# The second attention moved into the expert layer ahead of it, with its two weight products joined

**Profiler page.** How to read it: one execution, slowest core, us unless ns; L and a number is a source line. 1 busy time by engine, 2 the same in 40 slices (tenths; PEclk the granted TensorE clock), 3 DMA queues, 4 the chain that set the end, 5 groups by cost and what they waited for, 6 DMA issues and landing times. The chain is left out here.

```text
span 1232.8 us, 15264 instructions
## 1 busy us (share of the span) xinstructions
PE 957.1 (78%) x5115; PEld 660.6 (54%) x5115; DVE 750.1 (61%) x1190; ACT 470.8 (38%) x671; POOL 422.6 (34%) x360
## 2 busy tenths in 40 slices
PE   5888758779999999316881338989987758868997
PEld 2655525556666666105761217854445435546886
DVE  5677373967777777484137973357755467734444
ACT  2444323236666666112221214334431145524230
POOL 5344031146666666233121264010002041216631
PEclk9899677889999999757895658989998879988999
DMA  7000111337777665722110013000000120013000
GB/s 284 2 1 2 52 49 43 120 107 257 249 262 281 236 238 191 301 98 85 35 60 0 1 51 105 32 19 1 1 1 1 69 111 1 1 35 103 35 18 35
DMA packets 31982, 110.09 MB, mean 89 GB/s; under 512 B 4321, under 2 KB 4641, under 8 KB 28577
## 3 DMA queue, kind: packets, MB, share of 16 engines
q1 hardware_dynamic: 24384, 84.47, 19.0%
q0 software_dynamic: 7520, 24.65, 6.2%
HBM read 130.07 MB, written 16.78 MB: 119 GB/s over the span
## 5 line engine op out<-in xcount | busy, mean ns | idle before, releaser
L1035 POOL DMA_INDIRECT f_picks<-f_turn_xn,f_target x47 | 117.0, 2489 | 68.4 <-ACT f_turn_xn L975 68.1
L1337 PE MATMUL banks<-f_t_dn,f_z 128*128 128x512 f32 x188 | 88.5, 593 | 0.6 <-issue 0.6
L164 PE MATMUL banks<-ident,a_turn_xn 128*128 128x128 f32 x64 | 16.2, 413 | 76.4 <-DVE a_turn_xn L172 76.4
L106 POOL TENSOR_TENSOR a_ahead_var_eps<-mean_var,eps 128x1 f32<-128x1 f32 x32 | 6.3, 197 | 192.6 <-DVE mean_var L102 192.6
L1171 DVE TENSOR_TENSOR f_gu_lo<-f_t_gu,f_gu_hi 128x2048 fp32r<-128x2048 f32 x24 | 55.0, 2294 | 12.5 <-ACT f_gu_hi L961 11.6
L1029 POOL DMA_INDIRECT f_turn_xn<-f_xn_rows,f_token x47 | 47.5, 1011 | 40.6 <-DVE f_token L1165 17.9
L1171 DVE TENSOR_TENSOR f_xn_lo<-f_t_gu,f_xn_hi 128x2048 fp32r<-128x2048 f32 x23 | 52.7, 2292 | 12.2 <-ACT f_xn_hi L961 12.2
L164 PEld LDWEIGHTS banks<-ident,a_turn_xn 128*128 128x128 f32 x64 | 11.2, 209 | 81.9 <-DVE a_turn_xn L172 81.8
L2146 ACT ACTIVATE a_e<-banks 128x1024 f32<-128x1024 f32 x32 | 32.8, 1024 | 52.2 <-PE banks L2245 52.1
L961 ACT CAST f_gu_hi<-f_t_gu 128x2048 fp32r x24 | 45.7, 1906 | 9.1 <-DMA f_t_gu<-in_f_gu 6.4
L968 ACT ACTIVATE f_sil<-banks 128x256 f32<-128x256 f32 x47 | 18.1, 384 | 79.8 <-PE banks L244 79.8
(11 more groups left out here) (441 smaller groups left out, 2867.9 us busy)
## 6 DMA issues: line engine op xcount, KB each, us to landing
f_t_gu<-in_f_gu SPq DMA_DIRECT2D x47, 1024.0 KB
f_t_dn<-in_f_dn SPq DMA_DIRECT2D x47, 512.0 KB
f_t_gu<-f_picks SPq DMA_DIRECT2D x6, 1024.0 KB, 8.3
raw<-in_ctx_rows SPq DMA_DIRECT2D x4, 1024.0 KB, 5.0
f_xn_rows<-f_turn_xn SPq DMA_DIRECT2D x9, 256.0 KB, 2.3
x_res<-in_x SPq DMA_DIRECT2D x8, 256.0 KB, 6.0
a_ctx<-in_ctx SPq DMA_DIRECT2D x2, 1024.0 KB, 13.0
a_out_mask<-in_mask SPq DMA_DIRECT2D x1, 2048.0 KB, 15.8
```

Of the source, the lines that this page charges most:

```text
L164: mm = pe.transpose(self.core.psum[:, self.first_bank + b % 2, c * P:(c + 1) * P], self.xn[:, b % self.rows, c * P:(c + 1) * P], self.core ...
L1035: pool.indirect_dma_start(dram["f0_picks_flat"], bass.IndirectOffsetOnAxis(ap=target[:, t:t + 1], axis=0), t_y[:, t % F0_BUFS, :], None).t ...
L1337: mm = pe.matmul(ps[:, TY_BANK + t % 2, :], t_zt[:, t % 2, c, :], t_dn[:, t % F0_BUFS, c, :], start=c == 0, stop=c == F0_IC - 1)
```

**Starting point.**

| what | value |
| --- | --- |
| time before, median of 3 | 1229.75 us (1226.36 to 1233.53) |
| the profiled execution: its own time | 1234.57 us |
| its span in the profile | 1232.8 us |
| PE busy over the span | 957.1 us (78%) |
| VectorE (DVE) busy | 750.1 us (61%) |
| ScalarE (ACT) busy | 470.8 us (38%) |
| PE busy, and granted clock, 510 to 540 us | 0.00 of 30 us, 0.50 |
| DVE busy, 520 to 540 us | 19.13 of 20 us |
| PE busy, and granted clock, 600 to 620 us | 17.94 of 20 us, 0.71 |
| PE busy, and granted clock, 300 to 340 us | 39.79 of 40 us, 1.00 |

**Computes.**

```python
x = x + _L0_ffn_ref(_layernorm(x), ...)          # 16 experts, each row goes to 4, and a shared one
x = x + _L1_xattn_ref(_layernorm(x), ctx, ...)
x = x + _L1_ffn_ref(_layernorm(x), ...)

def _L0_ffn_ref(x, ...):
    ...
    out = jnp.einsum('eti,ehi->th', zw, Wd)      # weighted sum of the four picked experts
    out = out + jax.nn.silu(x @ Sg.T) * (x @ Su.T) @ Sd.T

def _L1_xattn_ref(text, features, Wq, bq, Wk, bk):   # one head; 8 batches of 128 rows, 128 keys each
    Q = jnp.einsum('btx,dx->btd', text, Wq) + bq
    K = jnp.einsum('bpx,dx->bpd', features, Wk) + bk
    scores = jnp.einsum('btd,bpd->btp', Q, K) * scale
    attn = jax.nn.softmax(scores, axis=-1)
    return jnp.einsum('btp,bpd->btd', attn, features)
```

**Change tried.** The third layer's attention no longer has a function or a barrier of its own. The product of the key weights with the query weights, and three small products with the biases, are made in the expert layer ahead of its tiles: two column groups before the shared expert's down product and two behind the routing's `tokens`, with the bias products. Behind the last tile PE makes the "keys" of all eight batches, already multiplied with that product, as 10 jobs of four products; the last job of each half makes one row. The blocks then follow one another, one step per block: VectorE adds a block's picks, norms the block before, and adds the attended rows of the one before that. All products of the attention are plain float32, without a split. The picks have 3 buffers in place of 5.

```diff
--- before.py
+++ after.py
+def second_norm(core, scope):
+    core.next = 1 - core.next
+    norm = Ahead(core, scope, "second")
+    core.next = 1 - core.next
+    return norm
...
-        picks = [t_gu[:, i, :, :] for i in range(F0_BUFS)] + [turned.xn[:, i:i + F0_TOPK, :] for i in (0, F0_TOPK)]
+        picks = [t_gu[:, i, :, :] for i in range(F0_BUFS)]
...
+                sp.dma_start(a_bias[:, :, :], dram["a1_bias"]).then_inc(a_bias_loaded, 16)
+                sp.wait_ge(gu_lo_ready, 1)
+                sp.dma_start(core.raw[:, 0, :], dram["a1_wk"]).then_inc(a_w_loaded[0], 16)
+                sp.wait_ge(dn_lo_ready, 1)
+                sp.dma_start(core.raw[:, 1, :], dram["a1_wq"]).then_inc(a_w_loaded[1], 16)
...
+                    if t == 2 * F0_BUFS:
+                        sp.wait_ge(a_joined_done, NC)
+                        sp.wait_ge(a_vec_done, 1)
+                        for h in range(HALVES):
+                            sp.dma_start(a_ct[:, h, :, :].rearrange("p c n -> p (c n)"), dram["ctx_turned"][h])\
+                              .then_inc(a_ct_loaded[h], 16)
                 load_dn(F0_TILES - 1)
                 core.prefetch(sp, "f0")
+                sp.wait_ge(t_gu_done, F0_TILES)
+                sp.dma_start(chunked(a_rows[1]), dram["ctx_rows"][1]).then_inc(a_rows_loaded[1], 16)
+                sp.wait_ge(t_y_done, F0_TILES)
+                sp.dma_start(chunked(a_rows[0]), dram["ctx_rows"][0]).then_inc(a_rows_loaded[0], 16)
...
+                def take_joined(c):
+                    act.wait_ge(a_joined_done, c + 1)
+                    act.copy(a_joined[:, c, :], ps[:, c, :]).then_inc(a_joined_ready, 1)
...
+                def take_keys(n):
+                    half, m = divmod(n, KEY_JOBS)
+                    act.wait_ge(a_keys_done, n + 1)
+                    bank = JOB_BANK + n % 2
+                    if m == NC:
+                        ins = act.activation(a_row[:, half * HT:(half + 1) * HT], ps[0:1, bank, :], ACT.Identity,
+                                             bias=a_vec[0:1, 2 * NC:], scale=1.0)
+                    else:
+                        if half == 1 and m == 0:
+                            for i in range(F0_BUFS):
+                                act.wait_ge(t_stored[i], 16 * len(range(i, F0_TILES, F0_BUFS)))
+                        ins = act.activation(a_keys(half, m), ps[:, bank, :], ACT.Identity,
+                                             bias=a_vec[:, NC + m:NC + m + 1], scale=a_scale)
+                    ins.then_inc(a_keys_ready, 1)
...
+                def exponentials(b):
+                    act.wait_ge(a_max_ready, b + 1)
+                    if b >= 2:
+                        act.wait_ge(a_e_turned, b - 1)
+                    act.activation(a_e[:, b % 2, :], ps[:, S_BANK, 0:P], ACT.Exp, bias=a_negmax[:, b:b + 1],
+                                   scale=1.0, accum_out=a_total[:, b:b + 1]).then_inc(a_exp_ready, 1)
...
+                act.wait_ge(y_done, B)
+                take_joined(0)
+                take_joined(1)
                 act.wait_ge(owner_ready, 3)
                 tile_gu_hi(0)
+                take_joined(2)
+                take_joined(3)
+                take_vec()
                 tile_gu_hi(1)
                 tile_x(0)
...
+                for n in range(HALVES * KEY_JOBS):
+                    take_keys(n)
+                for s in range(1, B + 2):
+                    if s >= 2:
+                        exponentials(s - 2)
+                        take_turned(s - 2)
+                    if s <= B:
+                        take_rows(s - 1)
...
-                ahead.pool(pool)
+                for s in range(B + 2):
+                    if s < B:
+                        ahead.scale(pool, s)
+                    if s >= 2:
+                        late.scale(pool, s - 2)
+                pool.wait_ge(late.rstd_ready, B)
...
+                def add_pick(b, k):
+                    if k:
+                        dve.wait_ge(picks_added, F0_TOPK * b + k)
+                    dve.scalar_tensor_tensor(out=core.x[:, b, :], in0=picks[b % len(picks)][:, k, :],
+                                             scalar=weight[:, b, k:k + 1], in1=core.x[:, b, :],
+                                             op0=ALU.mult, op1=ALU.add).then_inc(picks_added, 1)
+                def rows(b):
+                    dve.wait_ge(ahead.rstd_ready, b + 1)
+                    if b == 0:
+                        dve.wait_ge(t_y_done, F0_TILES)
+                    if b >= 2:
+                        dve.wait_ge(a_turned, b - 1)
+                    dve.tensor_scalar(a_xn[:, b % 2, :], core.x[:, b, :], ahead.mean(b), ahead.rstd(b),
+                                      ALU.subtract, ALU.mult).then_inc(a_xn_ready, 1)
+                def maxima(b):
+                    dve.wait_ge(a_scores_done, b + 1)
+                    dve.tensor_reduce(a_negmax[:, b:b + 1], ps[:, S_BANK, 0:P], AX.X, ALU.max, negate=True)\
+                       .then_inc(a_max_ready, 1)
+                def add_attended(b):
+                    dve.wait_ge(a_exp_ready, b + 1)
+                    dve.reciprocal(a_inv[:, b:b + 1], a_total[:, b:b + 1]).then_inc(a_inv_ready, 1)
+                    dve.wait_ge(a_inv_ready, b + 1)
+                    dve.wait_ge(a_y_done, b + 1)
+                    dve.scalar_tensor_tensor(out=core.x[:, b, :], in0=ps[:, A_BANK + b % 2, :],
+                                             scalar=a_inv[:, b:b + 1], in1=core.x[:, b, :],
+                                             op0=ALU.mult, op1=ALU.add).then_inc(a_x_ready, 1)
+                    dve.wait_ge(a_x_ready, b + 1)
+                    late.dve(dve, b)
...
-                for b in range(B):
-                    dve.wait_ge(picks_loaded[b], 16)
-                    for k in range(F0_TOPK):
-                        if k:
-                            dve.wait_ge(picks_added, F0_TOPK * b + k)
-                        dve.scalar_tensor_tensor(out=core.x[:, b, :], in0=picks[b % len(picks)][:, k, :],
-                                                 scalar=weight[:, b, k:k + 1], in1=core.x[:, b, :],
-                                                 op0=ALU.mult, op1=ALU.add).then_inc(picks_added, 1)
-                    dve.wait_ge(picks_added, F0_TOPK * (b + 1))
-                    ahead.dve(dve, b)
+                for s in range(B + 2):
+                    if s < B:
+                        dve.wait_ge(picks_loaded[s], 16)
+                        add_pick(s, 0)
+                        add_pick(s, 1)
+                    if 1 <= s <= B:
+                        rows(s - 1)
+                    if s < B:
+                        add_pick(s, 2)
+                        add_pick(s, 3)
+                        dve.wait_ge(picks_added, F0_TOPK * (s + 1))
+                        ahead.dve(dve, s)
+                    if s >= 2:
+                        add_attended(s - 2)
+                    if 1 <= s <= B:
+                        maxima(s - 1)
...
+                    if t < 2:
+                        pe.wait_ge(a_joined_ready, 3 + t)
...
+                def join(c):
+                    pe.wait_ge(a_w_loaded[0], 16)
+                    pe.wait_ge(a_w_loaded[1], 16)
+                    pe.wait_ge(z_ready, F0_JOBS if c >= 2 else F0_JOBS - 1)
+                    for d in range(NC):
+                        mm = pe.matmul(ps[:, c, :], a_wk[:, d, c * P:(c + 1) * P], a_wq[:, d, :],
+                                       start=d == 0, stop=d == NC - 1)
+                    mm.then_inc(a_joined_done, 1)
...
+                def keys(n, c):
+                    half, m = divmod(n, KEY_JOBS)
+                    bank = JOB_BANK + n % 2
+                    if c == 0:
+                        if n == 0:
+                            pe.wait_ge(a_joined_ready, NC)
+                            pe.wait_ge(a_vec_ready, 2)
+                            pe.wait_ge(t_z_ready, F0_TILES)
+                        else:
+                            pe.wait_ge(a_keys_ready, n - 1)
+                        if m == 0:
+                            pe.wait_ge(a_ct_loaded[half], 16)
+                    if m == NC:
+                        mm = pe.matmul(ps[0:1, bank, :], a_vec[:, c:c + 1], a_ct[:, half, c, :],
+                                       start=c == 0, stop=c == NC - 1)
+                    else:
+                        mm = pe.matmul(ps[:, bank, :], a_joined[:, c, m * P:(m + 1) * P], a_ct[:, half, c, :],
+                                       start=c == 0, stop=c == NC - 1)
+                    if c == NC - 1:
+                        mm.then_inc(a_keys_done, 1)
+                def turn_rows(b):
+                    pe.wait_ge(a_xn_ready, b + 1)
+                    if b >= 2:
+                        pe.wait_ge(a_xt_ready, b - 1)
+                    for c in range(NC):
+                        mm = pe.transpose(ps[:, XT_BANK + b % 2, c * P:(c + 1) * P],
```

(278 more changed lines are left out.)

3 lines of the change are left out of this document (added).

**Predicted.** PE's keys were to bound the first scores, then VectorE the steps: tiles end near 515 us, keys 551, six steps 591, next layer 606 against 659.05. So 1229.75 - 53 = 1177 us, range 1162 to 1196 us.

**Effect.** The edit saved 3.3% of the run time.

| | before | changed |
| --- | --- | --- |
| median | 1231.64 us (1226.36 to 1246.58, 4 runs) | 1190.11 us (1184.24 to 1193.18, 4 runs) |
| span in the profile | 1232.8 us | 1182.5 us |
| last tile's product to the next layer's first row | 157.86 us | 93.45 us |
| routing's last product to the first tile's | 9.07 us | 21.89 us |

The ratio is 0.9671 (95% interval 0.9613 to 0.9729). The profiled execution of the changed kernel, 1184.24 us, is the fastest of its four; the others took 1189.36 to 1193.18 us at a mean granted clock of 0.874 to 0.879 (this one 0.889).

What follows compares the result with a forecast made beforehand.

Steps and rivals of the forecast that it cites:

- The keys bound the first scores, not the picks: Behind the last tile: PE's 40 key products, 34 to 39 us, not VectorE's picks, set when the first scores come.
- The price of a plain float32 product, at most 0.98 us: New attention products on PE: one plain float32 product of 512 columns costs at most 0.98 us.
- the strongest way to the other side: PE at 1.2 GHz through all new float32 products, every step's chain exposed: about +65 us, 1242 us; slower given 0.02.
- The tiles start 12 us later: Ahead of the expert tiles: new weight and bias products delay them 12 us; last product ends near 515, not 503 us.
- First scores near 551 us: After the tiles: the keys end near 551 us, and VectorE waits until then for the first scores.
- 6.7 us a step: Six more attention steps: VectorE sets the pace with picks, norm, addition and statistics, about 6.7 us each, 40 us in all.
- 15 us for the last two blocks and a barrier: End of attention, from 591 to near 606 us: a serial chain of scores, exponential and output, estimated at 13 us, plus barrier.
- the predicted 606: Start of the next layer after attention, forecast near 606 us against 659.05 us before, 53 us less.

**Why the prediction was right, and what it mis-sized.**

The prediction was that the kernel becomes faster, to 1177 us, by 53 us; measured were 1190.11 us, 41.5 us less by the medians and 50.3 us less between the two profiled spans. The measured time lies in the range of 1162 to 1196 us, toward its slow end.

**Main cause.** Before, 157.9 us passed from the last tile's product to the next layer's first row, and PE was idle for 44 us of them while picks were loaded and added; the changed kernel needs 93.5 us. In the trace of the kernel before, this is PE's first product of the attention:

```profile
547.12 1.97 PE L164 MATMUL banks<-ident,a_turn_xn 128*128 128x128 f32 x8 [43.97 <-DVE a_turn_xn L172]
```

Two parts of about the same size make the difference. With the same new arithmetic but the keys held back until the last pick was added, the stretch was 124.3 us and the kernel took 1219.25 us; letting only that wait go made it 89.9 us and 1182.29 us. So the keys' 34 us disappear under the picks. In the changed kernel itself, which mixes the adding of picks with the attention's steps, the overlap is worth 30.9 us. The other 33.6 us come with one barrier less, no splits and fewer products inside attention: without the overlap PE was busy for 63.0 of 77.9 us, where the old layer held it for 81.7 of 112.5 us. Both stretches by window (length, busy time of PE, PE's weight loads, VectorE, ScalarE, GpSimd, granted clock, share of DMA, GB/s), the old layer first:

```profile
546.50:659.00 112.50, 81.66 (x352) 65.67 (x352) 45.51 (x65) 31.64 (x49) 28.73 (x21) 0.79 0.15 54
...
566.60:644.50 77.90, 63.00 (x216) 31.31 (x216) 20.22 (x51) 18.54 (x43) 7.75 (x19) 0.94 0.00 1
```

How the 33.6 us divide between the joined weights, the missing splits, the barrier and the higher clock of the second stretch was not tried. The price of the change stands ahead of the tiles: 12.8 us more between the routing's last product and the first tile's. The kernel without overlap, with its stretch 33.6 us shorter, took only 15.7 us less than before (1.3%).

**Point by point.**

- *The keys bound the first scores, not the picks: right.* They took 34.9 us (34 to 39 were predicted). VectorE stood idle for 14.97 us before the maximum of the first scores, and with half of the keys put behind the first blocks' scores that maximum came 12.5 us sooner. The picks began 13.8 us behind the tiles, and not some 10 us as before; under the keys this cost nothing. In the changed kernel a load of context rows is issued ahead of the picks' loads; whether it delays them was not tried.
- *The price of a plain float32 product, at most 0.98 us: right.* In the series of keys it is 0.43 us for each of two records, 0.86 us, against 0.23 us from one float32r pass of the old layer to the next:

```profile
560.58 0.39 PE L243 MATMUL banks<-a_ct_lo,a_w_hi 128*128 128x512 f32 x1
...
560.81 0.39 PE L244 MATMUL banks<-a_ct_hi,a_w_lo 128*128 128x512 f32 x1
```

  By the Trainium skill, "FP8 and Floating Point Precision", section "TensorE Precision Notes", a true FP32 product makes four passes through the array; the ratio of 3.7 is close to that. What was named as the strongest way to the other side, PE at half clock through all the new products, did not come: the granted clock was 1.00 over the keys and over the eight weight products ahead of the tiles, and lower only in the one-column bias products and in the steps.
- *The tiles start 12 us later: mis-sized.* Their first product came 14.8 us later by the clock of the span and their last 16.0 us. Of the 14.8 us, 1.2 us lay already in the layers before, 0.8 us in the shared expert and the routing, and 12.8 us behind the routing. PE's new work there was 16 us, as predicted (15 to 18). What was missed is the order on ScalarE: the second tile's weight copy stood behind the bias results. With that copy put ahead of them the tiles began 3.2 us sooner (one trace).
- *First scores near 551 us: mis-sized.* The keys ended at 553.8 us, because the last tile ended 4.1 us later than forecast, and turning the rows, copying them and forming the scores put the first maximum 2.9 us behind that.
- *6.7 us a step: mis-sized.* The steps took 7.07 us. That VectorE alone sets the pace is not what the trace shows: in the longer steps it waits for PE, whose clock is then low. Three steps by window (columns as above):

```profile
556.70:564.30 7.60, 5.59 (x18) 3.78 (x17) 6.13 (x13) 1.31 (x4) 1.24 (x4) 0.59 0.36 105
571.80:578.40 6.60, 4.61 (x17) 3.23 (x17) 6.14 (x13) 1.31 (x4) 1.11 (x4) 0.75 0.28 94
578.40:585.70 7.30, 5.53 (x17) 3.75 (x17) 6.11 (x12) 1.31 (x4) 1.61 (x6) 0.52 0.25 95
```

  VectorE's work is the same 6.1 us in each; PE's grows from 4.6 to 5.6 us as the clock falls from 0.75 to 0.52 or 0.59, and the step with it. The other three steps fit: 7.50 us at a clock of 0.51, 6.90 us at 0.75 and 6.56 us at 0.74.
- *15 us for the last two blocks and a barrier: mis-sized the other way.* It was 11.4 us.

In sum the next layer began at 610.6 us instead of the predicted 606: the tiles' end, the way to the first scores and the six steps were 4.1, 1.6 and 2.4 us longer, and the end was 3.6 us shorter, so that part of the error cancelled by luck. Of the 13 us between the forecast and the median these terms are 4.6 us, less 1.9 us by which the layers behind became shorter in the trace. Another 4.8 us come from the start of the sum: the traced execution of the kernel before took 1234.57 us, and the sum began at the median of 1229.75 us. The last 5.9 us lie between the profiled execution of the changed kernel (1184.24 us) and the median of its executions, of which no trace shows where they lose time.

**What to carry to other kernels.**

Look for a stretch in which the busiest engine waits for loads and another engine's additions, and put work there that depends on neither: here 34 us of products disappeared under the picks when one wait was taken away. Moving work ahead is paid for where it lands, so read the order on every engine there, not only on the one that does the work. Before mixing two phases step by step, see what stands ahead of the first step: with all keys ahead of it the mixed order was 3.6 us longer than one phase after the other, with half of the keys ahead 4.3 us shorter (one trace each).

**What was not expected of the hardware.**

A product with one column is far from free: the 64 records of the bias products took 8.77 us, 0.137 us each, where a record of 512 columns takes 0.43 us in the keys. Their weight loads were busy for 8.99 of 9.05 us. The 0.137 us are a mean over two clocks: at a granted clock of 1.00 a record came every 0.10 us (20 in 2.00 us), at 0.50 every 0.20 us (12 in 2.40 us). By the Trainium skill, "TensorE: Matmul & The Clock Gate", section "LDWEIGHTS (loading the stationary operand)", the load's time goes with the stationary operand's columns, divided by 1.2 GHz. An estimate from that for 128 columns is 0.107 us; the spacing at full clock is close to it, and the spacing at half clock is nearly twice as long.

PE's clock fell during these small products. In windows of the changed kernel (length, busy time of PE, PE's weight loads, VectorE, ScalarE, GpSimd, granted clock, share of DMA, GB/s): the weight products, the bias products, the wait behind them, the first tile, and then two parts of the bias products.

```profile
248.80:255.70 6.90, 6.90 (x20) 3.13 (x18) 3.81 (x8) 1.54 (x2) 3.72 (x3) 1.00 0.23 57
255.75:264.80 9.05, 9.05 (x74) 8.99 (x73) 0.00 (x0) 0.59 (x1) 0.02 (x1) 0.80 0.14 43
264.80:270.50 5.70, 1.04 (x4) 0.65 (x5) 2.89 (x2) 2.60 (x4) 0.94 (x1) 0.50 0.15 46
270.50:274.50 4.00, 3.98 (x10) 3.13 (x11) 0.00 (x0) 0.00 (x0) 0.00 (x0) 0.50 0.00 0
...
258.00:260.00 2.00, 2.00 (x20) 2.00 (x20) 0.00 (x0) 0.00 (x0) 0.00 (x0) 1.00 0.00 0
262.00:264.40 2.40, 2.40 (x12) 2.40 (x12) 0.00 (x0) 0.00 (x0) 0.00 (x0) 0.50 0.00 0
```

PE counts as busy all through the bias products, and yet the granted clock went from 1.00 to 0.50 (1.2 GHz) while they ran, ahead of the wait; the first tile's products then ran at 0.50. The same fall shows in the trace with the bias results behind the second weight copy: 1.00 from 253 to 255 us and 0.50 from 257.0 to 259.4 us, both within these products.
